# Layer-3 products moved to other slots, squares turned earlier, dense features padded to 128 rows

### What does this kernel compute?

```python
x0 = xk = e                                  # 512 x 39 x 16
for W in (f0, f1, f2):                       # (39*39, 128), (128*39, 128), (128*39, 128)
    z = einsum('bfd,bgd->bfgd', x0, xk).reshape(b, f * g, d)
    xk = einsum('bpd,pm->bmd', z, W); outs.append(xk)
z = concatenate(outs, axis=1).sum(-1)        # 512 x 384
h = concatenate([z, dense_ctx], axis=1)      # 512 x 400
h = maximum(h @ W_top1 + b_top1, 0)          # 512
h = maximum(h @ W_top2 + b_top2, 0)          # 256
y = h @ W_top3
```

### Which lines change?

The four `layer3_g` products of a group stand in slot 9 of their own group and in slots 0, 4 and 5 of the next, in place of slots 5 to 8 of the next. The transposes of `turn_squares` run after slot 7 in place of slot 9 (but for the first group). The operands of the dense features have 128 rows in place of 17, with zeros in the added weight rows. In the last chunk the last three products get banks of their own, and VectorE keeps the last one.

```diff
-G_AT = 5
+G_SLOTS = (9, 0, 4, 5)
...
-def g_slot(c, gi, s, first):
-    i = s - G_AT
-    if not 0 <= i < TILES or (first and gi == 0):
-        return []
-    return [(c - 1, QS - TILES + i) if gi == 0 else (c, TILES * (gi - 1) + i)]
+def g_slot(c, gi, s):
+    if s not in G_SLOTS:
+        return []
+    i = G_SLOTS.index(s)
+    q = QS * c + TILES * (gi if i == 0 else gi - 1) + i
+    return [(q // QS, q % QS)] if q >= 0 else []
...
-        wtd = sb("wtd", [DENSE + 1, H1])
+        wtd = sb("wtd", [P, H1])
-        dense_sb = sb("dense_sb", [DENSE + 1, B])
+        dense_sb = sb("dense_sb", [P, B])
...
# ScalarE, after the chunks
-            for q in range(QS - TILES, QS):
-                keep_g(CHUNKS - 1, q, (g_ps, base_ps, l2_ps[:, 0], l2_ps[:, 1])[q % TILES])
+            for q in range(QS - 3, QS - 1):
+                keep_g(CHUNKS - 1, q, (base_ps, l2_ps[:, 0])[q - QS + 3])
...
# VectorE
             nc.vector.memset(dense_sb[:], 1.0).then_inc(filled, 1)
+            nc.vector.memset(wtd[:], 0.0).then_inc(filled, 1)
...
-                        if two_ahead and s == 9:
+                        if two_ahead and s == (9 if G == 0 else 7):
                             turn_squares(G + 2, (gi + 2) % GROUPS)
...
             join_x2(n, 1, 1)
+            dve.wait_ge(g_done, QS * CHUNKS)
+            nc.vector.tensor_scalar(gs[:, end % 2].rearrange("p f b -> p b f")[:, SB8 * (QS - 1):SB8 * QS, :],
+                                    l2_ps[:, 1, 0:SB8 * FG].rearrange("p (b f) -> p b f", f=FG), 1.0, None,
+                                    ALU.mult).then_inc(g_kept, 1)
...
# TensorE, after the chunks
+            layer3_g(end, QS - 3, base_ps, False)
             pe.wait_ge(z1_ok, NG)
             for m in range(H1 // P):
                 mlp1_early(end, m, l1_ps, m == 0)
-            for q in range(QS - TILES, QS):
-                if q == QS - 2:
-                    pe.wait_ge(fma_done, FMAS * NG)
-                layer3_g(end, q, (g_ps, base_ps, l2_ps[:, 0], l2_ps[:, 1])[q % TILES], q % TILES == 0)
+            pe.wait_ge(fma_done, FMAS * NG)
+            layer3_g(end, QS - 2, l2_ps[:, 0], False)
+            layer3_g(end, QS - 1, l2_ps[:, 1], False)
```

More of the change, by code:

```diff
@@ L234, in _ @@
             load_eblk(0, 0)
-            sp.wait_ge(filled, 1)
+            sp.wait_ge(filled, 2)
             sp.dma_start(dense_sb[0:DENSE, :], dense_t).then_inc(dense_in, 16)
@@ L389, in chunk @@
                         scale(G, gi, s, 1, first)
-                        for cc, q in g_slot(c, gi, s, first):
+                        for cc, q in g_slot(c, gi, s):
                             keep_g(cc, q, g_ps)
@@ L652, in chunk @@
                                 layer3_and_mlp(c, gi, s, v)
-                        for of, q in g_slot(c, gi, s, first):
+                        for of, q in g_slot(c, gi, s):
                             layer3_g(of, q, g_ps)
@@ L658, in _ @@
             pe.wait_ge(top_in, 96)
-            pe.wait_ge(filled, 1)
+            pe.wait_ge(filled, 2)
             pe.wait_ge(dense_in, 16)
```

### What does the profiler show before the change?

One profiled execution on the slowest core, in us unless ns is written; L12 is line 12 of the kernel. 1 busy time (PEld: TensorE's weight loads), 2 busy tenths in 40 slices (PEclk: granted clock), 3 DMA queues, 4 the chain that ended last, 5 costly groups with the idle time before them and its releaser, 6 DMA issues.

```text
span 690.7 us, 10121 instructions
## 1 busy us (share of the span) xinstructions
PE 643.9 (93%) x2792; PEld 482.7 (70%) x2792; DVE 492.9 (71%) x1513; ACT 394.4 (57%) x1319; POOL 508.5 (74%) x358
## 2 busy tenths in 40 slices
PE   0489999999999999999999999999999999999997
PEld 0167777677777777777776777777777777777767
DVE  2578878787878768676687768675788876766660
ACT  2155666576657465564666656563575756555560
POOL 6788888888897868776688878866779874556550
PEclk9999999999999999999999999999999999999999
DMA  6543932313132221312213131311213221000000
GB/s 208 131 113 80 311 99 43 94 37 97 40 85 52 49 84 17 92 37 69 60 18 104 31 92 37 86 48 21 84 36 87 50 69 60 5 0 6 0 1 2
DMA packets 76939, 45.44 MB, mean 66 GB/s; under 512 B 57664, under 2 KB 60608, under 8 KB 76626
## 3 DMA queue, kind: packets, MB, share of 16 engines
q1 hardware_dynamic: 71762, 43.51, 22.2%
q0 software_dynamic: 5120, 1.29, 2.6%
HBM read 41.49 MB, written 1.97 MB: 63 GB/s over the span
## 4 chain that ended last, share of the span: by engine, by line
PE 82%; DVE 9%; POOL 3%; issue 2%; DMA 2%; SPq 1%; ACT 0%; DVEq 0%
PE l_ps L561 19%; PE l_ps L563 18%; PE l_ps L562 18%; PE l_ps L546 13%; DVE xd L446 8%; PE g_ps L574 5%; PE z_ps L582 5%; POOL e_g L272 3%; PE z_ps L605 1%; PE z_ps L595 1%; PE z_ps L589 1%; DVE xd L442 1%; DMA shifted<-e_dram 1%; DMA e_g<-in_table,idx_all 0%; PE z_ps L596 0%
## 5 line engine op out<-in xcount | busy, mean ns | idle before, releaser
L352 ACT ACTIVATE scaled<-l_ps,ebd 128x128 f32<-128x128 f32 x1216 | 331.4, 384 | 232.1 <-PE l_ps L563 210.2
L446 DVE SCALAR_TENSOR_TENSOR xd<-l_ps,ebd,xd 128x128 f32<-128x128 f32 x1216 | 350.4, 345 | 143.6 <-PE l_ps L563 138.7
L561 PE MATMUL l_ps<-w1h,x1h 128*128 128x512 f32 (+1 forms) x640 | 317.8, 496 | 15.1 <-DVE xd L446 12.6
L292 POOL TENSOR_TENSOR scaled<-scaled 128x1024 f32<-128x1024 f32 x96 | 229.2, 2387 | 124.9 <-ACT scaled L352 124.1
L563 PE MATMUL l_ps<-w1h,x1l 128*128 128x512 f32 (+1 forms) x640 | 248.4, 388 | 0.0
L562 PE MATMUL l_ps<-w1l,x1h 128*128 128x512 f32 (+1 forms) x640 | 248.4, 388 | 0.0
L272 POOL DMA_INDIRECT e_g<-in_table,idx_all x160 | 156.0, 975 | 31.3 <-issue 15.4
L561 PEld LDWEIGHTS l_ps<-w1h,x1h 128*128 128x128 f32 x640 | 120.7, 189 | 73.1 <-issue 30.0
L562 PEld LDWEIGHTS l_ps<-w1l,x1h 128*128 128x128 f32 x640 | 121.2, 189 | 40.1 <-issue 24.1
L546 PE MATMUL l_ps<-shifted,w 120*128 120x512 f32 x224 | 115.9, 604 | 27.2 <-DVE shifted L415 27.2
L563 PEld LDWEIGHTS l_ps<-w1h,x1l 128*128 128x128 f32 x640 | 120.2, 188 | 24.5
(11 more groups left out here) (55 smaller groups left out, 169.2 us busy)
## 6 DMA issues: line engine op xcount, KB each, us to landing
shifted<-e_dram SPq DMA_DIRECT2D x112, 240.0 KB
base<-e_dram SPq DMA_DIRECT2D x16, 240.0 KB
e_g<-in_table,idx_all POOLq DMA_INDIRECT x160, 2.6
gs<-in_f SPq DMA_DIRECT2D x1, 2496.0 KB, 11.6
w<-in_f SPq DMA_DIRECT2D x1, 2496.0 KB, 12.8
eblk<-ebd SPq DMA_DIRECT2D x128, 10.0 KB
e_dram<-e_g SPq DMA_DIRECT2D x16, 80.0 KB
tq<-e_dram SPq DMA_DIRECT2D x64, 16.0 KB
```

What stands on the lines that cost most here:

```text
L292: nc.gpsimd.tensor_tensor(s[step + 1], s[step], s[step + 1], ALU.add).then_inc(pool_added, 1)
L352: last = nc.scalar.activation(scaled[:, 2 * ja + tt, i * M:(i + 1) * M], l2_ps[:, 2 + tt, i * M:(i + 1) * M], ACT.Copy, scale=ebd[:, gi, t ...
L446: nc.vector.scalar_tensor_tensor(out=acc, in0=y, scalar=e_col, in1=acc, op0=ALU.mult, op1=ALU.add).then_inc(fma_done, 1)
L561: nc.tensor.matmul(y, xh, w1h[:, rows], start=True, stop=False)
```

### How long did it take before?

| what | value |
|---|---|
| time, median of 3 runs | 694.08 us (693.02 to 695.25) |
| profiled execution | 692.52 us, span 690.7 us |
| TensorE matmul busy | 643.9 us, 93% |
| GpSimd busy | 508.5 us, 74% |
| VectorE busy | 492.9 us, 71% |
| ScalarE busy | 394.4 us, 57% |
| chain that ended last | TensorE 82%, VectorE 9%, GpSimd 3% |
| granted TensorE clock | 0.9 or more of full speed in all 40 slices |

### What was expected?

The prediction took TensorE, mainly its stream of layer-2 products, to bound the kernel. From 694.1 us it took 11 (filled waits and hidden gaps), 3.4 (padding) and 0.6 (tail): 679 us, between 674 and 687.

### What happened to the run time?

Run time went down by 2.9%.

The changed kernel takes 673.12 us (672.54 to 674.31), the kernel before 693.76 us beside it: a ratio of 0.9711, 95% interval 0.9696 to 0.9727, so 20.6 us less. The forecast was 679 us, between 674 and 687: the direction was right, the gain came out at 20.6 us against about 15, and the time lies 0.9 us under the range.

A forecast was written before the change was run, and what follows sets the result against it.

The forecast's parts named there:

- The price of a product: One layer-3 product costs TensorE 0.55 us; three leaving slots 6, 7 and 8 take about 1.65 us per group off.
- The waits to be filled: TensorE's waits for VectorE at slot edges, 29 times, 12.6 us in total; moved products fill 10 us of them.
- shorter gaps that the records hide: Gaps of TensorE not in the recorded waits, taken to give 1 us beside the 10 us of filled waits.
- The padding: Top-layer products: 1.20 us a group would become 0.92 us without the 17-row operand, 0.28 us 12 times, 3.4 us.
- The transposes in an earlier slot: Moving the squares' transposes from slot 9 to 7 lets VectorE start slot 0 earlier; no size of its own.
- The tail's 0.6 us: Before TensorE's last products, a 0.80 us wait for ScalarE's four results; keeping two early and one by VectorE saves about 0.6 us.
- The way to a slower kernel: Slot 9's product waits 1 us for GpSimd's late half in each of 16 groups, about 700 us; slower had chance 0.03.

### Why the gain was larger than predicted

**The main cause: products moved from slots where TensorE is the limit into slots where it stood waiting.** Moving one layer-3 product from slot 8 to slot 4 alone took 692.83 us to 685.1 us, and slot 4 did not get longer (3.26 us before, 3.25 us with the product). The products in slots 9 and 0 gave 9.7 us more than the padding alone (687.84 to 678.18 us), and slot 4 another 5.1 us on top of that (678.18 to 673.12 us); it is less than the 7.7 us alone, as TensorE then waits for VectorE at the end of slot 9 in six groups. Together the moves are worth 14.7 us and the padding 5.0 us of the 20.6 us; the remainder of about 1 us is within the spread of the kernel before between the calls (692.66 to 693.76 us).

**The price of a product, forecast at 0.55 us from the distance of two starts, was right.** Slot 7, which lost a whole one, went from 4.16 to 3.62 us.

**The waits to be filled were mis-sized, and this is the largest miss.** The prediction took the recorded waits of TensorE for VectorE, 12.6 us, as what there is to fill, and 11 us as the gain: 10 us of them and 1 us of shorter gaps that the records hide. The moves brought 14.7 us. The recorded waits did fall by 9.9 us, to 2.7 us, so the hidden part was about 4.8 us and not 1 us. That 9.9 us meets the forecast of 10 us so well is partly luck: with the products in slots 9 and 0 but none in slot 4, the recorded waits fell by only 2.6 us and the kernel gained 9.7 us; the product in slot 4 then took 7.3 us off the recorded waits and 5.1 us off the time.

Three things are missing from the record. A recorded wait starts at the modelled end of a matmul, about 0.16 us after the next one could have started; for 29 stalls this is 29 x 0.16 = 4.6 us. The stalls of 0.25 to 0.31 us at the end of slot 0, in eight of the fifteen groups after the first, are not recorded at all. And the first matmul after a stall is followed by the next one after 0.31 to 0.34 us in place of 0.23. The distances at the ends of slots 0, 4 and 9 of the groups after the first, less the usual spacing, add up to 2.3 + 11.4 + 5.1 = 18.8 us, and the slower first matmuls to 3.7 us more. From that pool, 14.7 us is what was gained. Slots 0 and 9 hold about 9.5 us of it, and the two products there brought 9.7 us; slot 4 holds about 13 us, of which one product of 0.55 us in each of fifteen groups can take 8.3 us at most.

**The padding was mis-sized too.** The forecast was 0.28 us for each of 12 groups of eight top-layer matmuls, 3.4 us: 1.20 us against eight times the mean of the tail's products, 0.92 us. The group really takes 0.81 us with 128 rows: its last product is followed by the next layer-2 matmul after 0.14 us already (309.17 to 309.31), which the mean of the tail doesn't have; 12 x 0.39 = 4.7 us, and 0.37 us came in the tail, where such products stand as well. The padding alone measured 5.0 us. That the 17-row operand makes the difference was right. Half of the loss lies in the dense product itself (0.41 us to the next start in place of 0.22), half in the products ahead of it and behind it (0.32 us each in place of 0.22 and 0.23). With 32 rows in place of 128 the group is back at 1.20 us and the kernel at 677.52 us. The Trainium skill, TensorEngine Tiling (Array Packing), section Tiling Modes (Available Configurations and Key Properties), lists row-tiled modes of 64 and 32 rows and states that a change of the tiling mode drains TensorE. The loss at 17 and at 32 rows, on both sides of the dense product, fits such a change; that the mode is what changes is not shown by a run here. The contraction with 120 rows shows no such loss: in the changed kernel, with the next matmul, it takes 0.46 + 0.64 us from 360.07 to 361.17, and less one spacing of 0.23 us that is 0.87 us for 512 columns, against 0.55 us for a layer-3 product of 320 columns, which scales to 0.88 us.

**The transposes in an earlier slot were counted as help for slot 0 and did nothing.** With them back after slot 9 the kernel took 674.01 us (671.88 to 674.17) against 673.12 us (672.54 to 674.31), and the slots were equally long. The likely reason is that the product behind slot 0 covers the time for which the transposes had held VectorE; the transposes were not moved without it.

**The tail's 0.6 us did not come.** The prediction saw ScalarE's four copies in line as what holds the last 78 products, the layer-3 sums of the last chunk; these started 6.97 us after the last layer-2 unit before and 7.10 us after. ScalarE keeps fewer results there now, but VectorE's adds stand ahead of the last two layer-3 products, and TensorE waits 1.5 us for them. The first of these adds took 1.18 us in place of 0.68 us. It ends 0.41 us after an add of GpSimd in both kernels (last section), and GpSimd's add began 1.65 us after the last unit in place of 1.16: the product gone from slot 8 had brought the last unit forward, and not GpSimd's adds. With one product moved back from slot 4 to slot 8, VectorE's add took 0.69 us and the distance was 6.60 us, no less than with the padding alone.

**The way to a slower kernel, GpSimd's half coming late for the product in slot 9, did not happen.** TensorE has only one wait for the sum of both halves after the change, the 1.5 us in the tail.

### What carries over to other kernels?

Where one engine's stream is the limit in some stages and waits for another engine in others, move work that can run in either into the waiting stages, and look for them by the distance of starts between stages: the list of waits undercounts short stalls of a pipelined engine, here 12.6 us for about 18.8 us. A small matmul of few rows between full ones is priced with its neighbours, and padding it to the full array can be cheaper than leaving it small: here 0.81 us in place of 1.20 us for a group of eight.

### What did the runs show of the hardware that was not expected?

- VectorE's add of 128 x 384 in the tail took 1.18 us when it began 0.24 us after an add of the same size on GpSimd, and 0.68 us when it began 0.73 us after it (647.62 after 647.38 in the changed kernel, 668.22 after 667.49 in the kernel before). Either way it ended 0.41 us after GpSimd's. The lines of the kernel before, then of the changed one:

```profile
667.49 1.00 POOL L294 TENSOR_TENSOR scaled<-scaled 128x384 f32<-128x384 f32 x1 [0.18 <-ACT scaled L352]
668.22 0.68 DVE L530 TENSOR_TENSOR scaled<-scaled 128x384 f32<-128x384 f32 x1 [0.45 <-ACT scaled L352]
668.56 0.92 POOL L297 TENSOR_TENSOR scaled<-scaled 128x256 f32<-128x256 f32 x1
668.93 0.83 DVE L532 TENSOR_TENSOR scaled<-scaled 128x256 f32<-128x256 f32 x1
...
648.46 0.92 POOL L299 TENSOR_TENSOR scaled<-scaled 128x256 f32<-128x256 f32 x1
648.83 0.83 DVE L535 TENSOR_TENSOR scaled<-scaled 128x256 f32<-128x256 f32 x1
```

  In all seven kernels VectorE's add of 384 columns ends 0.41 to 0.42 us after GpSimd's and the one of 256 columns 0.28 us after it. The four kernels with a product in slot 4 show the long form of the first (1.17 to 1.18 us), the three without one the short form (0.68 to 0.69 us). GpSimd's own add took 0.99 to 1.00 us in all of them. It looks as if VectorE's add made no headway until GpSimd's was through; this is read from these times, and no run set the two apart.
- In one profile of the changed kernel the 78 products of the tail were granted 0.84 of the clock over their stretch, part of it thus at the lower of the two levels (1.2 and 2.4 GHz), and took 10.57 us. In the 4.80 us before, TensorE had been busy for 2.59 us. The windows of that profile (stretch, us, busy time of each engine with the number of instructions, granted clock, DMA share, GB/s):

```profile
648.00:652.80 4.80, 2.59 (x16) 1.76 (x14) 3.17 (x5) 1.48 (x3) 1.82 (x3) 1.00 0.00 0
652.80:663.40 10.60, 10.57 (x78) 10.38 (x78) 0.00 (x0) 0.00 (x0) 0.00 (x0) 0.84 0.01 2
```

  This is not the change's alone. The same program with the transposes back after slot 9 was profiled at a mean clock of 1.000 over its span, after a tail of the same shape, and two of its three other runs had 0.997, as had two of the four runs of the changed kernel. In the profile of the kernel with one product moved from slot 8 to slot 4, the clock fell in the tail too, to a mean of 0.79 from 660 to 664 us, and there TensorE had been busy for all of the 5.00 us before.
